# Key and value products of an autocorrelation moved into the feed-forward before it, idle products placed anew, layer-norm means in banks of their own

**Profile.** How to read it: one execution, slowest core, us unless ns; L and a number is a source line. 1 busy time by engine, 2 the same in 40 slices (tenths; PEclk the granted TensorE clock), 3 DMA queues, 4 the chain that set the end, 5 groups by cost and what they waited for, 6 DMA issues and landing times.

```text
span 497.3 us, 6120 instructions
## 1 busy us (share of the span) xinstructions
PE 445.1 (90%) x1959; PEld 275.3 (55%) x1977; DVE 316.1 (64%) x687; ACT 231.8 (47%) x395; POOL 136.6 (27%) x140
## 2 busy tenths in 40 slices
PE   5889978999994797999999899899879999989996
PEld 2558766655552475566574656488423333456663
DVE  1778535699988575686437456555235675678775
ACT  4244525476672433544431074332146787554442
POOL 2698710067869800004400005034300000000000
PEclk9799998899998898899789889999999999999999
DMA  8921100300000310000000431300100000000000
GB/s 295 338 65 49 48 2 0 137 2 0 1 0 26 103 33 0 0 2 0 2 0 0 184 132 33 86 15 22 51 1 0 0 0 2 0 1 1 0 21 23
DMA packets 10865, 20.84 MB, mean 42 GB/s; under 512 B 1460, under 2 KB 9143, under 8 KB 10306
## 3 DMA queue, kind: packets, MB, share of 16 engines
q1 hardware_dynamic: 10130, 19.38, 11.3%
q0 software_dynamic: 704, 1.06, 0.7%
HBM read 18.86 MB, written 2.91 MB: 44 GB/s over the span
## 4 chain that ended last, share of the span: by engine, by line
PE 63%; DVE 15%; ACT 7%; issue 6%; POOL 4%; DMA 3%; SPq 0%; DVEq 0%; POOLq 0%; PEldq 0%; ACTq 0%
PE ps L753 7%; PE ps L757 6%; PE ps L754 6%; PE ps L689 4%; PE ps L594 3%; PE ps L1190 3%; PE ps L604 3%; PE ps L609 3%; PE ps L1108 2%; PE ps L933 2%; DMA w_heads<-in_heads 2%; PE ps L954 2%; PE ps L934 2%; PE ps L820 2%; PE ps L766 2%
## 5 line engine op out<-in xcount | busy, mean ns | idle before, releaser
L753 PE MATMUL ps<-xnh,wh 128*128 128x512 f32 x112 | 52.2, 466 | 2.6 <-DVE arena L1871 1.3
L594 PE MATMUL ps<-w_base 128*128 128x512 bf16 x206 | 52.3, 393 | 2.2 <-issue 0.5
L757 PE MATMUL ps<-xnl,wh 128*128 128x512 f32 x112 | 45.2, 404 | 0.0
L754 PE MATMUL ps<-xnh,wl 128*128 128x512 f32 x112 | 45.1, 402 | 0.0
L1355 ACT ACTIVATE hidh<-arena 128x512 fp32r<-128x512 f32 x40 | 25.2, 630 | 34.6 <-DVE arena L1882 30.7
L594 PEld LDWEIGHTS ps<-w_base 128*128 128x128 bf16 x224 | 21.5, 101 | 31.0 <-issue 12.6
L689 PE MATMUL ps<-context,arena 128*128 128x144 f32 (+2 forms) x240 | 32.3, 286 | 1.5 <-DVE xT L1667 1.5
L536 POOL TENSOR_TENSOR hidl<-arena,hidh 128x512 fp32r<-128x512 f32 x16 | 22.2, 1384 | 40.4 <-ACT hidh L1422 39.7
L689 PEld LDWEIGHTS ps<-context,arena 128*128 128x128 f32 (+1 forms) x240 | 29.9, 189 | 3.8 <-issue 2.3
L509 POOL CAST wh<-stage 128x384 fp32r<-128x384 f32 x28 | 15.1, 539 | 59.3 <-PE ps L757 55.6
L511 POOL TENSOR_TENSOR wl<-stage,wh 128x384 fp32r<-128x384 f32 x28 | 30.1, 1074 | 2.2
(11 more groups left out here) (306 smaller groups left out, 988.2 us busy)
## 6 DMA issues: line engine op xcount, KB each, us to landing
stage<-in_units SPq DMA_DIRECT2D x35, 192.0 KB, 2.4
arena<-in_w SPq DMA_DIRECT2D x1, 2464.0 KB, 9.3
w_heads<-in_heads SPq DMA_DIRECT2D x1, 1676.0 KB, 9.0
w_heads<-in_w SPq DMA_DIRECT2D x1, 1344.0 KB, 8.1
w_heads<-in_dft SPq DMA_DIRECT2D x1, 1280.0 KB, 5.5
sorted_x<-in_slots SPq DMA_DIRECT2D x1, 910.0 KB, 10.7
arena<-sorted_x SPq DMA_DIRECT2D x1, 585.0 KB, 4.5
w_a<-in_a SPq DMA_DIRECT2D x1, 580.0 KB, 9.2
```

The source lines that it names most:

```text
L594: mm(bank(b), idle_rows[:, 0:P], idle_rows[:, 4 * P:8 * P], start=True, stop=True)
L753: mm(o, unit_part(wh, u, n), hi, start=start, stop=False)
L754: mm(o, unit_part(wl, u, n), hi, start=False, stop=False)
L757: return mm(o, unit_part(wh, u, n), lo, start=False, stop=stop)
```

**Old kernel.**

| | before |
|---|---|
| time, median of 3 runs (lowest to highest) | 497.38 us (497.01 to 497.62) |
| profiled execution: its own time, its span | 499.1 us, 497.3 us |
| mean granted TensorE clock | 0.954 |
| PE busy | 445.1 us (90%) |
| DVE busy | 316.1 us (64%) |
| ACT busy | 231.8 us (47%) |
| POOL busy | 136.6 us (27%) |
| PE's share of the chain that ended last | 63% |

**Computes.**

```python
def _layernorm(x, eps=1e-05):
    m = jnp.mean(x, axis=-1, keepdims=True)
    v = jnp.var(x, axis=-1, keepdims=True)
    return (x - m) / jnp.sqrt(v + eps)
...
    # third attention: query is the normed x, key and value are the context
    Q = (query @ Wq + bq).reshape(Bq, Lq, H, Dk).transpose(0, 2, 1, 3)
    K = (key @ Wk + bk).reshape(Bq, Lk, H, Dk).transpose(0, 2, 1, 3)
    V = (value @ Wv + bv).reshape(Bq, Lk, H, Dk).transpose(0, 2, 1, 3)
    # K and V padded with zeros from 77 to 512 rows
    Qf = jnp.fft.rfft(Q, axis=2)
    Kf = jnp.fft.rfft(K, axis=2)
    corr = jnp.fft.irfft(Qf * jnp.conj(Kf), n=Lloc, axis=2)
    w, idx = jax.lax.top_k(corr.mean(axis=-1), top_k)      # top_k = 6
    w = jax.nn.softmax(w, axis=-1)
    shifted = (ar[None, None, None, :] + idx[..., None]) % Lloc
    rolled = jnp.take_along_axis(V[:, :, None, :, :], shifted[..., None], axis=3)
    out = jnp.einsum('bhk,bhkld->bhld', w, rolled)
    return out.transpose(0, 2, 1, 3).reshape(Bq, Lq, d) @ Wo + bo
...
x = x + _L0_xattn_ref(_layernorm(x), ctx_1024, ...)
x = x + _L0_ffn_ref(_layernorm(x), ...)
x = x + _L1_xattn_ref(_layernorm(x), ctx_1024, ...)
x = x + _L1_ffn_ref(_layernorm(x), ...)
x = x + _L2_xattn_ref(_layernorm(x), ctx_1024, ctx_1024, ...)   # the autocorrelation
x = x + _L2_ffn_ref(_layernorm(x), ...)
x = x + _L3_xattn_ref(_layernorm(x), ctx_1024, ...)
x = x + _L3_ffn_ref(_layernorm(x), ...)
```

**Modification.** The value and key products of the autocorrelation's context, and the four Fourier products of the key, move into the first steps of feed-forward 1; of the four Fourier products of the value, which stay in the autocorrelation, one comes ahead of the second chunk's mean of squares and three behind it. Twelve of the sixteen layer norms write their mean of squares to another bank than the centred values, so that `normalise` reads those from PSUM and the copy to SBUF goes away. Idle products are added, removed and moved in several places, and the spreading of the second attention's values comes some steps later in feed-forward 0.

```diff
...
+        VARIANCE = {(0, 0): 0, (1, 0): 1, (1, 1): 5, (3, 0): 1, (3, 1): 5, (4, 1): 0, (5, 1): 1, (5, 0): 0, (6, 0): 3, (6, 1): 5, (7, 0): 1, (7, 1): 5}
+        def var_bank(i, c):
+            return VARIANCE.get((i, c), ln_bank(i, c))
         def logit_bank(i, c):
...
                 pe.wait_ge(ln_sq, nth(i, c))
-                mm(bank(ln_bank(i, c)), w("base", "mean"), sq[:, c, :], start=True, stop=True).then_inc(ln_var, 1)
+                mm(bank(var_bank(i, c)), w("base", "mean"), sq[:, c, :], start=True, stop=True).then_inc(ln_var, 1)
...
                     spreads(i, heads)
+                else:
+                    keep_busy(8, 5)
                 scores(1)
...
                         queries(i, group, 1)
-                    if t >= NT and i == 0:
-                        keep_busy(3, 4)
+                    if t >= NT:
+                        keep_busy(3 if i == 0 else 2, 4 if i == 0 else 7)
                     if t == TPC + 2:
...
                         logits(i, 0)
+                if i == 1:
+                    keep_busy(2, 7)
...
                     pe.wait_ge(s["gT"], by_chunk(i, c))
+                    if i == 1 and g < 2:
+                        pe.wait_ge(A2["kvfs"], g + 1)
                     if g >= 2:
...
                         if i == 0:
+                            keep_busy(4, 5)
                             keys_values(1, "a1", "bv1")
-                            spreads(1, H1)
-                        keep_busy(4 if i == 0 else 10, 5)
+                        elif i == 1:
+                            context_spectra(0, 4, range(4))
+                        else:
+                            keep_busy(10, 5)
+                    if i == 1 and n == 1:
+                        context_keys_values()
+                        logits(i, second)
                     if n < N:
...
                         up_in(n)
+                    if i == 0 and n == 3:
+                        spreads(1, H1)
                     if n == 1:
-                        if late:
+                        if late and i != 1:
                             logits(i, second)
...
                         mean(2, 0)
+                keep_busy(6, 7)
                 queries(1, "a1", 0)
+                keep_busy(3, 7)
...
-            def autocorrelation():
-                s = A2
-                need("a2", "dft", "rows")
+            def context_keys_values():
+                need("a2", "rows")
                 for n, (name, bias) in enumerate((("wk", "bk2"), ("wv", "bv2"))):
...
                         ins = mm(o, row1[:, 0:S2], w("rows", bias, rows=1), start=False, stop=True)
-                ins.then_inc(s["kv"], 1)
+                ins.then_inc(A2["kv"], 1)
+            def context_spectra(n, first_bank, frequencies):
+                need("dft")
+                pe.wait_ge(A2["kvs"], 1)
+                for f in frequencies:
+                    ins = mm(ps[:, first_bank + f // 2, (f % 2) * B * P:(f % 2 + 1) * B * P], w("dft", "fwd", f * P, f * P + P, rows=S2),
+                             kv2[:, n, :, :], start=True, stop=True)
+                if frequencies[-1] == 3:
+                    ins.then_inc(A2["kvf"], 1)
+            def autocorrelation():
+                s = A2
                 center(4, 1)
                 slots_mean()
-                pe.wait_ge(s["kvs"], 1)
-                for n in range(2):
-                    for f in range(4):
-                        ins = mm(ps[:, 2 * n + f // 2, (f % 2) * B * P:(f % 2 + 1) * B * P], w("dft", "fwd", f * P, f * P + P, rows=S2),
-                                 kv2[:, n, :, :], start=True, stop=True)
-                    ins.then_inc(s["kvf"], 1)
-                    if n == 0:
-                        mean(4, 1)
+                context_spectra(1, 2, range(1))
+                mean(4, 1)
+                context_spectra(1, 2, range(1, 4))
                 slots_keys_values()
...
                 for c in range(B):
+                    if c == 1:
+                        keep_busy(4, 1)
                     pe.wait_ge(s["fold"], c + 1)
-                    if c == 1:
-                        pe.wait_ge(s["kvfs"], 1)
-                        keep_busy(3, 7)
                     for p in range(2):
...
                 pe.wait_ge(s["qs"], 2 * B)
-                pe.wait_ge(s["kvfs"], 2)
+                pe.wait_ge(s["kvfs"], 3)
                 for p in (1, 0):
...
+                keep_busy(4, 7)
                 for k, p in enumerate((1, 0)):
...
                 center(7, 0)
-                keep_busy(14, 3)
+                keep_busy(6, 3)
                 mean(7, 0)
...
                 act.wait_ge(ln_xc, nth(i, c))
-                nc.scalar.activation(sq[:, c, :], bank(ln_bank(i, c)), ACT.Square)
-                nc.scalar.activation(xn[:, c, :], bank(ln_bank(i, c)), ACT.Copy).then_inc(ln_sq, 1)
+                ins = nc.scalar.activation(sq[:, c, :], bank(ln_bank(i, c)), ACT.Square)
+                if (i, c) not in VARIANCE:
+                    ins = nc.scalar.activation(xn[:, c, :], bank(ln_bank(i, c)), ACT.Copy)
+                ins.then_inc(ln_sq, 1)
...
                 act.wait_ge(ln_var, nth(i, c))
-                own(nc.scalar.activation(rstd[:, c, :], bank(ln_bank(i, c)), ACT.Ln, bias=LN_EPS))
+                own(nc.scalar.activation(rstd[:, c, :], bank(var_bank(i, c)), ACT.Ln, bias=LN_EPS))
                 nc.scalar.activation(rstd[:, c, :], rstd[:, c, :], ACT.Exp, scale=-0.5).then_inc(ln_rstd, 1)
...
                         upper_x(i, second)
-                    if i == 0:
-                        values_in(1)
+                    if i == 1:
+                        act.wait_ge(A2["kv"], 1)
+                        nc.scalar.activation(kv2[:, :, :, :], ps[0:S2, 4, :], ACT.Copy).then_inc(A2["kvs"], 1)
                     router(i, second)
...
                         nc.scalar.activation(sg[:, n % 2, :], bank(n % 2), ACT.Silu, bias=t.get("b1", 0.0)).then_inc(s["s"], 1)
+                    if i == 0 and n == 0:
+                        values_in(1)
                     if n >= 1:
...
                         nc.scalar.activation(hidh[:, m % 3, :], hid[:, m % 3, :], ACT.Copy).then_inc(s["hh"], 1)
+                    if i == 1 and n in (1, 2):
+                        act.wait_ge(A2["kvf"], 1)
+                        nc.scalar.activation(kvf[:, 0, n - 1].rearrange("p b c -> p (b c)"), bank(3 + n), ACT.Copy).then_inc(A2["kvfs"], 1)
                     if i == 2 and n in (3, 5):
...
                 nc.scalar.activation(sqc[:, :], ctxT, ACT.Square).then_inc(A3["sqc"], 1)
-                act.wait_ge(s["kv"], 1)
-                nc.scalar.activation(kv2[:, :, :, :], ps[0:S2, 4, :], ACT.Copy).then_inc(s["kvs"], 1)
                 squares(4, 1)
...
-                def spectra(n):
-                    act.wait_ge(s["kvf"], n + 1)
-                    nc.scalar.activation(kvf[:, n].rearrange("p a b c -> p (a b c)"), ps[:, 2 * n:2 * n + 2, :], ACT.Copy).then_inc(s["kvfs"], 1)
-                spectra(0)
                 deviation(4, 1)
-                spectra(1)
+                act.wait_ge(s["kvf"], 2)
+                nc.scalar.activation(kvf[:, 1].rearrange("p a b c -> p (a b c)"), ps[:, 2:4, :], ACT.Copy).then_inc(s["kvfs"], 1)
...
                 dve.wait_ge(ln_rstd, nth(i, c))
-                v_.tensor_tensor(xn[:, c, :], xn[:, c, :], rstd[:, c, :], ALU.mult).then_inc(xn_ready, 1)
+                centred = bank(ln_bank(i, c)) if (i, c) in VARIANCE else xn[:, c, :]
+                v_.tensor_tensor(xn[:, c, :], centred, rstd[:, c, :], ALU.mult).then_inc(xn_ready, 1)
...
                 for n, (k, c) in enumerate(steps):
-                    if i == 0 and n == 1:
-                        spreads(1, H1)
                     if i in (1, 3):
...
                         rest(n - 1)
+                    if i == 0 and n == 3:
+                        spreads(1, H1)
                     dve.wait_ge(s["su"], z["su"] + n + 1)
...
-                dve.wait_ge(s["kvfs"], 1)
+                dve.wait_ge(s["kvfs"], 2)
                 for k, p in enumerate((1, 0)):
...
-                dve.wait_ge(s["kvfs"], 2)
+                dve.wait_ge(s["kvfs"], 3)
...
```

**Estimate beforehand.** The prediction took the order of work on TensorE to set the end where the change acts. Its terms, -6 + 1.5 - 3 - 1.5, or -9 us, gave 488.4 us, 8 in 10 between 483 and 493.5.

**Outcome.** Faster: a run takes 1.5% less time than it did.

The changed kernel takes 490.32 us (median of 4 runs, 488.31 to 491.86), beside 497.30 us (497.01 to 497.62) for the kernel before: a ratio of 0.985, 95% interval 0.981 to 0.988. In the experiments' runs the kernel before had medians of 498.9 and 498.1 us, with single runs from 492.9 to 503.0 us; the ratios leave out runs over 1.5% above the fastest of their kernel, and all medians and the table of clocks further down take every run.

A forecast was written before the change was run, and what follows sets the result against it.

The forecast's parts named there:

- moving the context products: Autocorrelation: centre 2.7 us earlier, mean 2.7, one product fewer behind 0.9; 6 us off the path, feed-forward 1 paying 1.5 net.
- the path's low clock: From feed-forward 1's last add to the query spectra: the 6 us gain assumed the granted clock, 0.73, stays as low.
- The other idle products: Idle products apart from those in the last layer norm and at the second attention's end: booked at zero.
- hold the clock: Start of feed-forward 1: idle products added at the second attention's end may hold the clock, giving back 1 to 2 us.
- Seven copies off the path: Some seven layer norms without overlap lose the copy to SBUF, about 0.5 us each: 3 us less.
- the multiplication reads the centred values from PSUM: Layer norms: the multiplication reads the same amount from PSUM, with no cost booked.
- Eight idle products fewer: Last layer norm, ahead of the mean: 1.7 us less, booked as 1.5 because some of that norm's copy is inside it.

**Why the prediction was right or wrong.**

The main cause of the gain is the granted TensorE clock, and the part of the change that raised it most is the idle products placed anew (products whose results nobody reads, issued while TensorE waits). Put alone on the kernel before they took it to 0.977 (0.970 to 0.984) of its time, at a mean clock of 0.981 instead of 0.957; the whole change took it to 0.985, at 0.970; the whole change without them only to 0.9915 (0.987 to 0.996), at 0.961. A line fitted over 84 runs of all kernels gives 0.37 us for each 0.001 of mean clock; times brought to the same mean clock by it are called times at equal clock here. By this estimate the clock makes up 4.8 of the 8.0 us between the means of the changed kernel (490.2 us) and the kernel before (498.2 us in 35 runs; the four runs timed beside the changed kernel had 497.3). The other 3.2 us remain at equal clock and belong to the other parts of the change, as they are there without the new idle products too.

The prediction said 488.4 us and 490.3 were measured. The sum held within its range, but with luck: the terms for the moved products and for the copies were too large, and a term put at zero filled the gap.

- The step that failed was the largest: that moving the context products takes 6 us off the path from the last add of feed-forward 1 to the query spectra, for a cost of 1.5 us in feed-forward 1. In a trace of the kernel before with the move alone, that path did fall by 8.0 us, but feed-forward 1 grew by 4.7 us: more of its start ran at the lower clock level, the new products among it. The kernel took 495.7 us, 0.9955 of before (0.991 to 1.000). With everything else as changed and the products put back (with one layer-norm copy), it took 490.4 us (485.9 to 495.6), no more than with them moved. At equal clock the move is worth about 2 us either way, not 4.5. The prediction let the path's low clock stand as it was. It was 0.69 to 0.77 in the three traces with the products in their old place and 1.00 in the five with them moved; but with the move alone the mean clock of ten runs was 0.959, beside 0.957 before, so what the path gained in clock was lost elsewhere.
- The other idle products were booked at zero, and with that the clock. This is the term that filled the gap: with the idle products as before and the rest as changed, the kernel took 493.7 us at a mean clock of 0.961, and at equal clock nothing is left of the 3.4 us between its mean and that of the changed kernel. The prediction did see that they might hold the clock, but only at the start of feed-forward 1 and for 1 to 2 us.
- Seven copies off the path, 3 us, was too much: with all copies back the kernel took 489.9 us, beside 490.3 us as changed, so nothing is left of it in the total; at equal clock the copies cost 1.7 us (standard error 0.6). What a copy costs depends on what else TensorE has to do. In the autocorrelation the path from the last add to the query spectra took 8.46 us with the copy and 7.97 without, both at a clock of 1.00; in the layer norm ahead of the fourth attention six idle products covered the copy, and from centre to mean it took 3.1 us with it and without.
- That the multiplication reads the centred values from PSUM at no cost was right: its median was 693 ns from SBUF and 690 ns from PSUM. The Trainium skill, "VectorE: DVE Perf Modes", section "The perf-mode tier table", has a float32 `tensor_tensor` at its basic rate from either memory; the trace agrees.
- Eight idle products fewer ahead of the last layer norm's first mean, 1.5 us: right. Fourteen stood in the chain with 3.02 us and six with 1.30; with fourteen alone put back the kernel took 1.2 us more at equal clock (standard error 0.5).

In these traces TensorE's clock has two levels, 1.2 or 2.4 GHz (0.50 and 1.00), and a stretch with a value between has both. At the start of the second attention of the kernel before, TensorE stood idle 1.7, 0.9 and 3.1 us ahead of three products in a row, and from 157.8 to 164.6 us its clock was 0.50. With idle products alone put into the three gaps the idle times were 0.4, 0.3 and 1.3 us, and the clock stayed at 1.00. By the Trainium skill, "TensorE: Matmul & The Clock Gate", section "What's actually happening", the lower level is the default and activity releases the throttle; this agrees with the traces. But it is no sure thing: the changed kernel has the same idle products there, and in its trace the clock fell 13 us later, to 0.51 from 170.8 to 177.8 us.

Three things stay open. Which of the added idle products did most is not shown, as they were only tried together. Nor is it shown where the gain of the moved products goes in total: with everything else as changed, putting them back made the path 8.7 us longer and feed-forward 1 only 2.1 us shorter in the two traces, and the medians of four runs each are level. And the whole change held a mean clock of 0.970 where the idle products alone held 0.981; with 4 and 6 runs that may be chance in part, but a part of it shows in the traces. The passes of the fourth attention ran at a clock of 0.95 and took 68.2 to 68.5 us in the changed kernel and in all four kernels made from it by putting one part back, and at 1.00 and 65.2 us in the kernel before and in those with the move alone or the idle products alone, in one trace of each. The one edit that those five share and the other three lack is the later spreading of the second attention's values in feed-forward 0, with its copy and idle products; no run put it back alone, so whether it is the cause is not shown.

**What to carry to other kernels.**

Where TensorE bounds a kernel, read the granted clock of the stretch before booking any of its rows, and ask what the row would take at the other level; work moved out of a slow stretch may carry the loss along, as here from the autocorrelation to feed-forward 1 when the products were moved and nothing else was changed. Time a change over several runs with the mean clock beside each, and compare at equal clock as well as in total: one trace of each kernel gave the move 8.6 us, and the runs gave it about 2. An idle product is cheap in a gap, where it may keep the clock up, and costs its full time where something is ready ahead of its end: eight of them took 1.7 us of the chain in the last layer norm.

**What the runs showed of the hardware that was not expected.**

The same kernel does not keep the same clock: 35 runs of the kernel before had mean clocks from 0.947 (503.0 us) to 0.971 (492.9 us), a spread as large as the effect of the change. Nor does the same stretch of instructions: with all layer-norm copies put back into the changed kernel, the passes of the fourth attention issue what they issue in the kernel before, and TensorE's first idle gap of 2.1 us is the same in both traces, yet they took 68.2 us at a clock of 0.95 there and 65.2 us at 1.00 in the kernel before.
